# Second layer: first tile begun and its weights split during the last batch's expert units, last experts by token parts, last tile's attention sums on GpSimd and its work in another order; a half-wide expert block computed in one bank

**Profiler page.** How to read it: one execution, slowest core, us unless ns; L and a number is a source line. 1 busy time by engine, 2 the same in 40 slices (tenths; PEclk the granted TensorE clock), 3 DMA queues, 4 the chain that set the end, 5 groups by cost and what they waited for, 6 DMA issues and landing times. The chain is left out here.

```text
span 808.1 us, 10609 instructions
## 1 busy us (share of the span) xinstructions
PE 721.6 (89%) x4038; PEld 599.5 (74%) x4038; DVE 518.1 (64%) x938; ACT 376.0 (47%) x781; POOL 126.5 (16%) x114
## 2 busy tenths in 40 slices
PE   1889999879999999999999999997579999999956
PEld 1768888667877789876888778875467888878845
DVE  4726566963875557555666447645438978889783
ACT  4767677553744425443344333343455354553321
POOL 5033353510000010000100001000121302223010
PEclk9979999979999999999999999999599999999978
DMA  4066443000000000000000000500000000000000
GB/s 169 2 186 229 126 129 95 1 1 0 1 1 1 2 0 1 1 1 1 1 1 0 1 1 1 209 1 0 1 0 1 1 26 1 26 1 1 27 0 27
DMA packets 21282, 25.75 MB, mean 32 GB/s; under 512 B 976, under 2 KB 19408, under 8 KB 20464
## 3 DMA queue, kind: packets, MB, share of 16 engines
q1 hardware_dynamic: 20576, 23.76, 8.8%
q10 hardware_dynamic: 656, 1.31, 0.4%
HBM read 22.91 MB, written 2.16 MB: 31 GB/s over the span
## 5 line engine op out<-in xcount | busy, mean ns | idle before, releaser
L1113 DVE TENSOR_TENSOR h_raw<-h_s,bank 128x512 f32<-128x512 f32 x104 | 71.3, 686 | 150.4 <-ACT h_s L1103 132.2
L1103 ACT ACTIVATE h_s<-bank 128x512 f32<-128x512 f32 x104 | 62.1, 597 | 186.1 <-PE bank L91 186.1
L1118 DVE TENSOR_TENSOR h_ring_lo<-h_raw,h_ring_hi 128x512 fp32r<-128x512 f32 x104 | 77.0, 740 | 0.1
L1107 ACT ACTIVATE h_ring_hi<-h_raw 128x512 fp32r<-128x512 f32 x104 | 64.7, 622 | 0.2 <-DVE h_raw L1113 0.2
L90 PE MATMUL bank<-fused_lo,h_ring_hi 128*128 128x256 f32 (+1 forms) x224 | 62.6, 280 | 0.0
L89 PE MATMUL bank<-l_xT_hi,l_wgu 128*128 128x512 f32 x128 | 52.5, 410 | 7.9 <-DVE l_h L2043 5.6
L89 PE MATMUL bank<-f_yT_hi,mlp_hi 128*128 128x512 f32 x128 | 52.5, 410 | 3.0 <-DVEq L1531 3.0
L89 PE MATMUL bank<-f_xT_hi,ffn_hi 128*128 128x512 f32 (+2 forms) x120 | 47.9, 399 | 7.7 <-DVE f_xT_lo L1568 7.1
L90 PE MATMUL bank<-l_xT_lo,l_wgu 128*128 128x512 f32 x128 | 51.0, 398 | 0.0
L91 PE MATMUL bank<-l_xT_hi,l_lo 128*128 128x512 f32 x128 | 50.9, 398 | 0.0
L91 PE MATMUL bank<-f_yT_hi,fused_lo 128*128 128x512 f32 x128 | 50.8, 397 | 0.0
(11 more groups left out here) (310 smaller groups left out, 2072.0 us busy)
## 6 DMA issues: line engine op xcount, KB each, us to landing
m_W<-m_scratch SPq DMA_DIRECT2D x16, 512.0 KB, 5.9
fused_raw<-in_fused SPq DMA_DIRECT2D x1, 3584.0 KB, 15.9
res<-in_x SPq DMA_DIRECT2D x4, 512.0 KB, 6.1
fused_raw<-in_fused SPq DMA_DIRECT2D x2, 1024.0 KB, 8.1
l_raw<-in_layer SPq DMA_DIRECT2D x1, 2048.0 KB, 10.3
out_x<-res SPq DMA_DIRECT2D x16, 128.0 KB, 1.8
l_raw<-in_layer SPq DMA_DIRECT2D x1, 1280.0 KB, 12.7
fused_raw<-in_fused SPq DMA_DIRECT2D x1, 1120.0 KB, 5.7
```

What stands on the lines that cost most here:

```text
L1103: self.nc.scalar.activation(self.s[u % 2][r, :], gate[r, :], ACT.Silu).then_inc(self.silu.sem, 1)
L1107: self.nc.scalar.activation(self.unit(i, u)[0], self.product(i, u), ACT.Copy).then_inc(self.hi.sem, 1)
L1113: self.nc.vector.tensor_tensor(out=self.product(i, u), in0=self.s[u % 2][r, :], in1=up[r, :], op=ALU.mult).then_inc(self.hidden.sem, 1)
L1118: self.nc.vector.tensor_tensor(out=lo, in0=self.product(i, u), in1=f32(hi), op=ALU.subtract).then_inc(self.lo.sem, 1)
```

**Timings so far.**

- median of 3 runs: 809.64 us (809.07 to 810.78)
- the profiled execution: its own time, its span: 809.85 us, 808.1 us
- TensorE matmul busy: 721.6 us (89%)
- VectorE busy: 518.1 us (64%)
- ScalarE busy: 376.0 us (47%)
- GpSimd busy: 126.5 us (16%)
- mean granted TensorE clock: 0.962

**Reference program.**

```python
xn = layernorm(x)
x = x + L0_attn(xn) + L0_ffn(xn)      # mLSTM block with a gated MLP (FF 1024); experts
xn = layernorm(x)
x = x + L1_attn(xn) + L1_ffn(xn)

def L0_ffn(x):                         # DFF 704, 8 experts of rank 16, top 2 of a softmax
    gate, up = x @ Wg.T, x @ Wu.T
    base = silu(gate) * up @ Wd.T
    acc = 0
    for e in range(8):
        h = silu(gate + x @ Ag[e].T @ Bg[e].T * 2) * (up + x @ Au[e].T @ Bu[e].T * 2)
        acc += (h @ Ad[e].T @ Bd[e].T * 2) * expert_w[:, e]
    return base + acc

def L1_attn(x):                        # 16 heads of 16; the sequence axis is the batch of 4,
    q, k, v = split(x @ weight_qkv.T)  # causal: row l attends to rows 0..l at the same token
    return softmax_causal(q * 16**-0.5 @ k) @ v @ weight_out.T

def L1_ffn(x):                         # of each 4 neighbours of h only the 2 largest in |h| stay
    h = silu(x @ w_gate) * (x @ w_up)
    return keep_2_of_4(h) @ w_down
```

**Patch.** The first layer's last 64-wide expert block gets gate and up side by side in one bank (the host lays the expand weights out with a strip of zeros). The second layer's weights are split in high and low parts at units 15 to 24 of the last batch; the first tile's rows of batches 0 to 2 are normalised at units 22 to 24, transposed ahead of the last down product, and their parts made before the block boundary. Weighing, back product, sums and statistics of the last batch move into `layer1_phase`, once for the first 128 tokens and once for the other 384, between the projections of the first tile. The first statistics use `bn_aggr`. In the last tile the attention sums are made on GpSimd by pairwise adds, VectorE takes the parts of the attention output ahead of the second comparison, and the last down products run one output bank after the other; half of each tile's rows is stored when its bank is added.

```diff
+    SPLIT_NEXT = {15: (0, 2), 17: (2, 3), 19: (3, 4), 20: (4, 6), 21: (6, 7), 23: (7, 8), 24: (8, 9)}
+    packed = lambda u: rows(u) < P
+    gate = lambda i, u: bank[2 * side(i, u)]
+    up = lambda i, u: gate(i, u)[P // 2:P, :] if packed(u) else bank[2 * side(i, u) + 1]
...
+                if packed(u):
+                    o = gate(i, u)
+                    if t == 0:
+                        for k in range(KD):
+                            last = product(nc, o[:, :], cut(both_of_last, a, k), cut(xT, a, k), k == 0, k == KD - 1)
+                    else:
+                        for n in range(2):
+                            last = product(nc, o[0:P if n else FT, :], wb[n][b], cut(op0[n] if t == 1 else low[n], a, a), False, True)
...
             down(B - 1, U - 2)
+            pe.wait_ge(hid.hidden.sem, hid.hidden.at(B - 1, U - 1))
+            l1.first.turn(pe)
             down(B - 1, U - 1)
-            experts_back(B - 1)
...
-                    if i == B - 1 and u in (TURN, TURN + 1):
-                        l1.split_high(act, u - TURN, u - TURN + 1)
+                    if i == B - 1:
+                        l1.split_high(act, *SPLIT_NEXT.get(u, (0, 0)))
+                        if u == U - 4:
+                            act.wait_ge(late_done.sem, late_done.at(B - 2, 2))
+                        if u in (U - 4, U - 3, U - 2):
+                            l1.first.norm(act, u - U + 4)
             hid.act_hi(act, B - 1, U - 1)
-            high_z(B - 1)
+            l1.first.high(act)
...
             hid.dve_lo(dve, B - 1, U - 1)
-            weigh_experts(B - 1)
-            low_z(B - 1)
-            add(B - 1)
-            late_statistics(B - 1)
+            l1.first.low(dve)
...
# layer1_phase, stores
-                sp.wait_ge(out_ready.sem, out_ready.at(i, 1))
                 for l in range(L):
+                    if l == 0:
+                        sp.wait_ge(half_out.sem, half_out.at(i, 1))
+                    elif l == L // 2:
+                        sp.wait_ge(out_ready.sem, out_ready.at(i, 1))
                     sp.dma_start(out4[:, l, i, :], res4[:, l, i, :]).then_inc(stored.sem, 16)
# layer1_phase, TensorE
-            turn_x(0)
-            pe.wait_ge(splitting.low, QKV)
-            project(0)
-            pe.wait_ge(splitting.low, GATE_UP)
-            pe.wait_ge(v_in.sem, v_in.at(0, L))
-            units(0, 0)
-            units(0, 1)
+            project_first(0)
+            experts_back(0)
+            project_first(1)
+            project_first(2)
+            turn_last_x()
+            project_first(3)
+            experts_back(1)
+            units(0, 0)
+            pe.wait_ge(v_in.sem, v_in.at(0, 2))
+            units(0, 1)
+            pe.wait_ge(v_in.sem, v_in.at(0, L))
...
+            def last_body(i):
+                for u in range(2, NF):
+                    units(i, u)
+                turn_o(i)
+                pe.wait_ge(out_ready.sem, out_ready.at(i, 0))
+                downs(i, 0)
+                attention_out(i)
+                last_downs(i, 1)
# ScalarE
-            norm(0)
-            high_x(0)
-            splitting.split_high(act, QKV, GATE_UP)
-            copy_qk(0, True)
-            copy_v(0, True)
+            high_z(0)
+            copy_first(0)
+            high_z(1)
+            copy_first(1)
+            norm_last()
+            copy_first(2)
+            high_last_x()
+            copy_first(3)
             act_silu(0, 0)
-            splitting.split_high(act, GATE_UP)
             act_silu(0, 1)
# GpSimd
-            products(0)
-            for i in range(C):
+            late(0)
+            products(0, range(2))
+            late(1)
+            products(0, range(2, L))
+            for i in range(C - 1):
                 weigh(i)
-                if i < C - 1:
-                    products(i + 1)
+                products(i + 1)
+            weigh_last(C - 1)
# in weigh_last, behind the product of row l (written to prod[l % 2])
+                    while n > 2:
+                        pool.wait_ge(pooled, steps)
+                        nc.gpsimd.tensor_tensor(out=p[:, 0:n // 2 * D], in0=p[:, 0:n // 2 * D], in1=p[:, (n - n // 2) * D:n * D], op=ALU.add).then_inc(pooled, 1)
+                        steps, n = steps + 1, n - n // 2
+                    pool.wait_ge(pooled, steps)
+                    nc.gpsimd.tensor_tensor(out=o[:, l, :], in0=p[:, 0:D], in1=p[:, D:2 * D], op=ALU.add).then_inc(summed.sem, 1)
# VectorE
-                for l in range(L):
-                    attended(i, l)
+                if following is not None:
+                    for l in range(L):
+                        attended(i, l)
                 for j in range(GP):
                     low(i, 0, j)
+                if following is None:
+                    low_o(i)
                 compare(i, 1)
...
-            low_x(0)
-            splitting.split_low(dve, QKV, GATE_UP)
+            weigh_experts(0)
+            low_z(0)
+            weigh_experts(1)
+            add_experts(0)
+            late_statistics(0)
+            low_z(1)
+            dve.wait_ge(preset, 1)
             reduce_scores(0, 0)
+            low_last_x()
+            add_experts(1)
+            late_statistics(1)
             reduce_scores(0, 1)
             times(0, 0)
-            splitting.split_low(dve, GATE_UP)
             reduce_scores(0, 2)
             reduce_scores(0, 3)
             centre(0)
             times(0, 1)
```

More of the change, by code:

```diff
@@ L1271, in fused_phase @@
     acc = [bank[6], bank[7]]
+    assert side(B - 1, U - 2) == 0
     chunk = lambda c: slice(c * P, (c + 1) * P)
@@ L1675, in _ @@
                         weigh_experts(i - 1)
-                    elif u == 2 and i:
-                        low_z(i - 1)
-                    elif u == 3:
+                    elif u == 2:
+                        if i:
+                            low_z(i - 1)
                         low_x(i)
-                        if i:
-                            add(i - 1)
+                    elif u == 3 and i:
+                        add(i - 1)
                     elif u == 4:
@@ L1707, in _ @@
                     split(i, u)
-                    if i == B - 1 and u in (TURN, TURN + 1):
-                        l1.split_low(dve, u - TURN, u - TURN + 1)
+                    if i == B - 1:
+                        l1.split_low(dve, *SPLIT_NEXT.get(u, (0, 0)))
             hid.dve_lo(dve, B - 1, U - 1)
-            weigh_experts(B - 1)
-            low_z(B - 1)
-            add(B - 1)
-            late_statistics(B - 1)
+            l1.first.low(dve)
+    rest = Shared()
+    rest.zprod, rest.zsum, rest.zhi, rest.zlo, rest.back, rest.back_added = zprod, zsum, zhi, zlo, experts_done, acc_free
+    rest.stats, rest.late_done, rest.stat_steps = late_ready, late_done, late_steps
+    rest.mask, rest.z, rest.wbd, rest.low_bank, rest.acc = mask, z, wbd, low_bank, acc
+    return rest
 def layer1_weights(nc, g, src):
@@ L1724, in layer1_weights @@
     assert at.at <= g.W0 + 8 * MLP_ALL
-    g.l_behind = at.at
-    wgu = Map(nc, g.l_behind)("l_wgu", [P, KD, 2, 4, FF // 4], fp32r)
+    behind, ahead = Map(nc, at.at), Map(nc, g.F_HI)
+    wgu = [[place(f"l_wgu{k}{n}", [P, 4, FF // 4], fp32r) for n in range(2)] for k, place in ((0, behind), (1, ahead))]
+    assert KD == 2 and behind.at - at.at <= 4 * (FFN_ROUTER + FFN_RANKS + 3 * KD * 2 * P)
     a, b, c = L1_QKV, L1_QKV + L1_GATE_UP, L1_QKV + L1_GATE_UP + L1_OUT
@@ L1741, in layer1_weights, with __init__, norm, turn @@
     made.views = views
-    return made
-def layer1_phase(nc, g, splitting, out):
+    made.spots = Shared()
+    made.spots.a, made.spots.c, made.spots.d = Map(nc, behind.at), Map(nc, ahead.at), Map(nc, g.FREE)
+    made.first = FirstTile(nc, g)
+    return made
+class FirstTile:
+    def __init__(self, nc, g):
+        self.nc, self.g, self.early = nc, g, B - 1
+        old = Map(nc, g.XN)
+        self.xs, self.xT, self.spare = old("l_xs", [P, B, D]), old.pair("l_xT0", [P, KD, S]), old
+        sg = g.counted
+        self.x_ready, self.xT_t, self.xT_hi, self.xT_lo = sg("l_x", 1, 1), sg("l_xTt", KD, KD), sg("l_xThi", KD, KD), sg("l_xTlo", KD, KD)
+        self.banks = [g.bank[0], g.bank[1]]
+        self.cols = slice(0, self.early * P)
+    def norm(self, act, l):
+        t = l * C
+        op = self.nc.scalar.activation(self.xs[:, l, :], self.g.res[:, t * D:(t + 1) * D], ACT.Identity,
+                                       bias=self.g.late_shift[:, t:t + 1], scale=self.g.late_rstd[:, t:t + 1])
+        if l == self.early - 1:
+            op.then_inc(self.x_ready.sem, 1)
+    def turn(self, pe):
+        pe.wait_ge(self.x_ready.sem, self.x_ready.at(0, 0))
+        for k in range(KD):
+            for l in range(self.early):
+                last = self.nc.tensor.transpose(self.banks[k][:, l * P:(l + 1) * P], self.xs[:, l, k * P:(k + 1) * P], self.g.ident[:, :])
+            last.then_inc(self.xT_t.sem, 1)
+    def high(self, act):
```

(97 more changed lines are left out.)

137 lines of the change are left out of this document (98 added, 39 removed).

**Outcome.** The edit saved 3.6% of the run time.

| | before | after |
|---|---|---|
| median | 809.46 us (809.07 to 810.78, 4 runs) | 780.58 us (778.10 to 782.02, 4 runs) |
| ratio | | 0.9643 (95% interval 0.9621 to 0.9665) |
| the profiled execution: its own time, its span | 809.85, 808.1 us | 779.57, 777.8 us |
| TensorE, VectorE busy | 721.6, 518.1 us | 714.2, 520.7 us |
| GpSimd busy | 126.5 us | 135.7 us |

The account below looks back on a forecast made before the run. It took TensorE to bound the batches, a serial chain the stretch between, and VectorE the last tile: 5.8 - 2 + 14 + 7.5 = 25.3 us gained, so 784.3 us; 777 to 794 in 8 of 10 cases.

Parts of the forecast that it names:

- the batches: First layer's batches, bounded by TensorE: packing gains 5.8 us, splits and normalising take 2 us back, 3.8 us net.
- the last tile: Second layer's final tile, bounded by VectorE: sums leave its path, down products end earlier, half the rows stored earlier; 7.5 us.
- the passage: Last expert unit to first tile's second product: serial chain falls from 41 us to 25 to 28, 14 us gained.
- nearly idle at half clock: TensorE's state claimed for the whole 41 us chain; 14 us gained at mostly full clock, only 8 at half clock.
- the start of VectorE's weighing: Where the forecast began the serial chain, at 560.94 us, ending with the first tile's second product at 601.97, 41 us.
- the packing: 64-wide expert block in four batches: 12 matmuls become 6 in each, 24 at 0.24 us, 5.8 us gained.
- the cost of the splits: Last batch: 14 us of splits and normalising on ScalarE and VectorE queue ahead of unit work, 2 us lost.
- the attention sums: Last tile: sums with their waits, 5.7 us, leave VectorE's path.

**Why the prediction was right in its total, and where its terms were off.**

The forecast was 784 us (777 to 794); the kernel takes 780.6, down from 809.5. The range held, with some luck: the batches gained 6.9 us more than forecast and the last tile 2.9 less, and these errors cancelled in part.

The main cause of the measured gain is the passage from the last batch's experts to the second layer, a serial chain of small steps from engine to engine: 42.2 us before, 27.2 after, 15.0 of the 30.3 us between the traces. The forecast gave it 14 us, from 41 us to between 25 and 28; that step was right in mechanism, and near in size with two slips. TensorE was nearly idle at half clock only in the first part of the passage, up to 575 us; in the next 25 us it was busy for 20.85. And the forecast counted from the start of VectorE's weighing. From there the changed kernel takes 23.3 us (553.05 to 576.33), less than forecast, but the weighing starts 3.9 us behind the last unit instead of 1.2, because the transposes and low parts of the early rows now stand in between. Which part of the change earns it, it had left open. Run in one line, projections only behind all of the experts' work, the passage took 30.7 us, so the overlap is worth 3.5. With seven of nine weight splits left in it, it took 30.9 us, so these are worth 3.7 there, and the last batch pays 2.3 for them. The other 8 or so, the preparation of three quarters of the first tile ahead of the passage, the work by parts and the two remaining splits, were not taken apart.

The step that failed first is the list of what changes in the batches. The forecast named the packing and the cost of the splits, 3.8 us net; the stage gained 10.65. Left out was the move of one VectorE operation, the low part of the experts' input, from unit 3 to unit 2 of each batch. It took away four waits of TensorE, 7.1 us in all. With that move alone undone the kernel took 788.3 us, 8.5 more, and 8.0 of it stood in the batches, 1.9 to 2.0 in each. It was to be read beforehand. The page of the kernel before has, at the products on the experts' input, an idle time of 7.7 us, 7.1 of it put down to that low part:

```profile
L89 PE MATMUL bank<-f_xT_hi,ffn_hi 128*128 128x512 f32 (+2 forms) x120 | 47.9, 399 | 7.7 <-DVE f_xT_lo L1568 7.1
```

In slices of 20 us that read 9 a wait of 1.8 us hardly shows.

The packing was forecast at 24 matmuls of 0.24 us, 5.8 us. Undone alone, it moved the last unit by 3.9 us in the trace, and the whole kernel by 1.2 us, too little to be resolved from runs that spread by 5 us. The term was too large by one batch: the packing gave 1.4 us in each of the first three and nothing in the last, where TensorE's waits for hidden low parts were 3.2 us with it and 1.8 without. Those waits belong to the splits: with seven of the nine made later they fell to 1.1 us in the last batch with the packing in place, as before the change. The 2 us for the splits were right (2.3). So the stage adds up: up to unit 20 of the last batch the gain is 11.7 us, against 7.9 of the move and 4.1 of the packing in three batches, 12.0; the last units give back 1.0, the packing's fourth share of 1.4 less the 2.3 to 2.4 by which the splits delay them.

The last tile was forecast at 7.5 us and gained 4.6. The forecast let the attention sums, 5.7 us with their waits, leave VectorE's path at no price, and that step failed. They left it, but ran on GpSimd at the same time as VectorE's comparison and votes (the steps that pick 2 of 4), which lost 5.05 us to them; TensorE waited 2.6 and 3.3 us for its next units, fell to half clock, and its last unit took 5.5 us instead of 2.8. That is 7.5 us between VectorE's products for the third and the eighth gate/up unit of this tile (22.6 against 15.1 us with the sums on VectorE). With the sums back on VectorE and all the rest kept, the kernel took 778.5 us, 1.3 to 2.1 less, and each vote took 0.68 or 0.69 us again. The times alone do not resolve that difference; the traces do in direction, as from that third product to the end of the kernel it took 44.2 us, against 44.9 to 47.6 in six traces with the sums on GpSimd. What did pay in the last tile is the order: the attention output's low part ahead of the second comparison, the last down products bank by bank, and the early store, 6.5 us together.

The Trainium skill, "SBUF — State Buffer", section "Who interferes with whom", says that a VectorE instruction with two SBUF inputs contends with a GpSimd instruction that reads SBUF, and that one with at most one SBUF input, outside the two-port modes, doesn't. The trace agrees: votes of two SBUF inputs went from 0.69 to 2.31 us and from 0.68 to 1.74, while the products with one input in a PSUM bank stayed at 0.68 in the same stretch. By that rule the conflict could have been foreseen, as both the comparison and the votes read two SBUF inputs.

**What to carry to other kernels.**

Where an engine reads 9 in every slice, look through its waits by releaser all the same: a wait of 1.8 us in each batch, ended by a low part made one unit too late in another engine's order, was worth over a quarter of this change (8.5 of 28.9 us), and its cure is a move of a few lines. Before work goes from VectorE to an idle GpSimd, look at what VectorE does at that time: its operations with both inputs in SBUF lost 5.05 us to GpSimd's here, and the move cost more than it freed. Work moved off a serial passage into a busy stretch is worth the difference of both sides (3.7 less 2.3 us here, by the traces), not its busy time on VectorE (7.7).

**What the runs showed of the hardware.**

The contention is two-sided and uneven. GpSimd's add of 256 elements took 2.33 us beside VectorE's comparison and 1.05 to 1.13 at its other places; VectorE's vote took up to 2.31 us instead of 0.69, its subtract for the weights' low part (512 elements, both inputs in SBUF) 1.92 instead of 0.68. The two longest votes look like waits for a whole instruction of GpSimd: one ran to 745.16 us, 0.55 us past the end of GpSimd's product (742.23 to 744.61), the next to 746.82, 0.54 us past the end of its add (744.69 to 746.28).

The opening can differ by 4 us from run to run. The kernel with seven of the nine weight splits made late has the same opening as the changed one, and in its trace the first hidden product came at 170.2 us; in the other seven traces it came at 174.2 to 175.2. Busy time by stretch, the changed kernel, then that one:

```profile
40.00:60.00 20.00, 16.29 (x71) 12.38 (x73) 6.17 (x10) 12.50 (x34) 6.38 (x6) 0.75 0.61 179
```

```profile
40.00:60.00 20.00, 16.20 (x104) 12.57 (x102) 7.97 (x13) 14.35 (x40) 6.13 (x6) 1.00 0.67 180
```

TensorE was busy as long in both, at a granted clock of 0.75 and 1.00, with 71 matmuls recorded in one and 104 in the other. So single traces of these kernels are compared stage by stage, from a point behind the opening.
